# Where GpSimd computes the low part of the first pair of heads in an attention block

## What was changed

In the loop over groups of GpSimd's `batch`, `q_low` of the next group's first pair stood behind the first of the four selects of the second pair. It now stands behind all four, directly in front of `q_low` of the second pair. No other engine's program changes.

```diff
@@ -847,13 +847,11 @@
                     past(b, g, 0, 3)
                     if g + 2 < G:
                         q_sums(b, g + 2, 1)
-                    past(b, g, 1, 0)
-                    if g + 1 < G:
-                        q_low(b, g + 1, 0)
-                    for kc in range(1, TC):
+                    for kc in range(TC):
                         past(b, g, 1, kc)
                     if g + 1 < G:
-                        q_low(b, g + 1, 1)
+                        for p in range(2):
+                            q_low(b, g + 1, p)
```

## The computation

```python
q = (_rmsnorm(x @ wq_a.T, q_a_ln_w) @ wq_b.T).reshape(B, S, H, QHD)
...
scores = jnp.einsum('bqhd,bkhd->bhqk', q_full, k_full) * softmax_scale
causal = jnp.tril(jnp.ones((S, S), dtype=bool))
scores = jnp.where(causal[None, None], scores, jnp.finfo(scores.dtype).min)
attn = jax.nn.softmax(scores, axis=-1)
out = jnp.einsum('bhqk,bkhd->bqhd', attn, v).reshape(B, S, H * VD)
```

## Where the time went without the edit

| | |
|---|---|
| median of 3 runs | 1138.33 us (1137.15 to 1142.36) |
| profiled execution | 1139.45 us, span 1137.7 us, granted clock 0.97 |
| TensorE (PE) busy | 1041.8 us, 92% |
| VectorE (DVE) busy | 646.8 us, 57% |
| ScalarE (ACT) busy | 456.8 us, 40% |
| GpSimd (POOL) busy | 387.2 us, 34% |
| one steady group, 397.71 to 416.59 | 18.88 us, PE busy 18.22, clock 1.00 |
| last maximum of the first pair on DVE in that group ends | 410.11 |

### One profiled run, no edit

The page is one execution under the profiler, slowest core; times in us unless marked ns, Lnnn a source line. Parts: engine busy times, 40 slices in busy tenths (PEclk is TensorE's granted clock), DMA queues, the critical chain, the costliest instruction groups (busy, mean ns, idle before and its releaser), DMA issues.

```text
span 1137.7 us, 18635 instructions
## 1 busy us (share of the span) xinstructions
PE 1041.8 (92%) x5894; PEld 689.4 (61%) x5894; DVE 646.8 (57%) x1921; ACT 456.8 (40%) x847; POOL 387.2 (34%) x436
## 2 busy tenths in 40 slices
PE   7736999999999999999999899999999999999897
PEld 1623555555777665665777565665777665664585
DVE  3743666674746566664736466664745566652522
ACT  0542545542331454552331455553322454551421
POOL 2002654630211555550211546451212555550101
PEclk9756999999999999999999999999999999999999
DMA  9932423330020421211020312121020421201000
GB/s 353 312 93 40 126 69 114 90 114 1 10 28 10 94 47 40 48 49 38 10 29 15 91 38 48 38 57 38 10 29 10 93 47 39 48 12 37 10 1 37
DMA packets 33018, 68.61 MB, mean 60 GB/s; under 512 B 4532, under 2 KB 7604, under 8 KB 31828
## 3 DMA queue, kind: packets, MB, share of 16 engines
q1 hardware_dynamic: 30616, 58.48, 20.4%
q10 hardware_dynamic: 2304, 8.91, 2.2%
HBM read 37.71 MB, written 4.24 MB: 37 GB/s over the span
## 4 chain that ended last, share of the span: by engine, by line
PE 46%; issue 13%; POOL 3%; ACT 2%; DMA 2%; DVE 2%; POOLq 0%; SPq 0%; ACTq 0%; DVEq 0%
PE ps L1200 7%; PE ps L1015 5%; PE ps L1039 5%; PE ps L1006 5%; PE ps L1040 5%; PE ps L1041 5%; PE ps L1054 4%; PE ps L1224 4%; PE ps L1047 3%; PE ps L1102 2%; DMA raw<-st 1%; POOL h_lo L708 1%; ACT pts L917 1%; POOL pts L837 1%; DMA qh<-mrow_sb 1%
## 5 line engine op out<-in xcount | busy, mean ns | idle before, releaser
L1277 DVE CUSTOM_DVE_ANT_0 ps<-ps,mask 128x512 f32<-128x512 f32 (+3 forms) x512 | 237.1, 522 | 139.0 <-PE ps L1015 132.8
L917 ACT ACTIVATE pts<-ps 128x512 f32<-128x512 f32 (+2 forms) x384 | 196.8, 524 | 119.9 <-PE ps L1041 112.3
L837 POOL TENSOR_SCALAR_AFFINE_SELECT pts<-pts 128x256 f32<-128x256 f32 x256 | 106.5, 433 | 234.2 <-ACT pts L917 234.2
L1039 PE MATMUL ps<-qh,k_hi 128*128 128x512 f32 (+2 forms) x384 | 174.3, 454 | 6.2 <-DMA qh<-mrow_sb 5.1
L828 POOL TENSOR_TENSOR ql<-raw,qh 96x1024 fp32r<-96x1024 f32 x64 | 152.6, 2387 | 32.8 <-ACT qh L904 32.7
L1040 PE MATMUL ps<-qh,k_lo 96*128 96x512 f32 (+2 forms) x384 | 138.9, 362 | 0.0
L1041 PE MATMUL ps<-ql,k_hi 96*128 96x512 f32 (+2 forms) x384 | 138.1, 360 | 0.0
L1015 PE MATMUL ps<-k_hi,qh 96*128 96x512 f32 (+3 forms) x512 | 119.2, 336 | 13.4 <-ACT qh L904 11.1
L1102 PE MATMUL ps<-g_sb,ut_sb 128*128 128x512 f32 x256 | 112.8, 594 | 2.6 <-DVE ut_sb L1295 2.6
L1015 PEld LDWEIGHTS ps<-k_hi,qh 96*128 96x128 f32 x512 | 86.8, 191 | 43.0 <-issue 25.3
L1006 PE MATMUL ps<-qnT,wq_sb 128*128 128x512 f32 x192 | 104.0, 632 | 9.1 <-PEq L456 5.5
(11 more groups left out here) (153 smaller groups left out, 1554.4 us busy)
## 6 DMA issues: line engine op xcount, KB each, us to landing
raw<-st SPq DMA_DIRECT2D x96, 256.0 KB, 4.2
wo_g<-wo ACTq DMA_DIRECT2D x8, 1024.0 KB, 4.5
x_sb<-x SPq DMA_DIRECT2D x4, 1024.0 KB, 5.6
x_res<-x SPq DMA_DIRECT2D x4, 1024.0 KB, 5.2
out<-ut_sb SPq DMA_DIRECT2D x16, 256.0 KB, 2.0
gate_raw<-wg SPq DMA_DIRECT2D x1, 2752.0 KB, 23.8
up_raw<-wu SPq DMA_DIRECT2D x1, 2752.0 KB, 13.6
down_raw<-wd SPq DMA_DIRECT2D x1, 2560.0 KB, 16.9
```

Of the source, the lines that this page charges most:

```text
L917: act.activation(p_of(kc, h0, nh), ps_of(kc, nh, i % 3), ACT.Exp, scale=SCALE).then_inc(e_done, 1)
L1039: pe.matmul(o, k_hi[:, k], qh[:, h0:h0 + nh, kc * P:], start=True, stop=False)
L1277: dve.tensor_tensor_reduce(ps[:, bank, off:off + n], ps[:, bank, off:off + n], mask[:, S - n:S], 1.0, NEG, ALU.add, ALU.max, mt[:, h * TC ...
```

## Expected

The prediction took TensorE, 92% busy, to set the time. It subtracted the 17.8 us wait for GpSimd's select from 1138.3, giving 1120.5, and predicted 1121 us, range 1117 to 1128.

## Measured

The edit saved 0.76% of the run time.

The changed kernel takes 1130.38 us in the median (1130.14 to 1131.45, 4 runs), against 1138.8 us before (1137.15 to 1142.36, 4 runs). The ratio is 0.9924, with a 95% interval of 0.9899 to 0.9948: 0.8% faster, or 8.4 us, where 17.8 us had been forecast. 1121 us was predicted, and the range of 1117 to 1128 us does not hold the result. The profiled execution took 1130.26 us, span 1128.5 us.

What follows compares the result with a forecast made beforehand.

Steps and rivals of the forecast that it cites:

- 6.1 us of gain: First batch's share of the forecast 17.8 us: the select wait before the row sums, about 1.0 us per group, goes away.
- TensorE sets the time, and the wait for the select goes away: Whole kernel: TensorE is 92% busy; selects of chunks 1 to 3 run before the row sums want them, removing 0.64 us.
- The wait is worth 17.8 us: TensorE's idle time between the row sums of chunks 0 and 1, 17.8 us in 24 places, all counted as gain.
- The late low parts cost nothing because the next group's scores want them later: GpSimd's low parts end near 411.9 and 414.3; next scores start about 415.95, leaving 4 and 1.7 us, no new wait.
- The maxima also stayed ahead of TensorE: At the transposition behind the row sums, VectorE's last maximum ends at 410.1, some 0.5 us before TensorE would ask.
- What follows on TensorE and VectorE in the group hangs from TensorE's order and moves earlier with it: Rest of each group after the row sums: claimed to move earlier once the 0.64 us wait goes away.
- the way to no gain: TensorE waits as long for VectorE's maxima or second pair's high part; kernel about 1138 us; within 0.5% given 0.05.

## Afterwards

### Why the prediction missed

**The main cause.** Putting the two low parts back to back on GpSimd laid them over two VectorE instructions that only the first batch has in its groups, and that make an eighth of the ternary down weights. Those then took 2.39 and 2.95 us instead of 0.62 and 0.97, VectorE came late to its maxima, and TensorE waited for the maxima in place of GpSimd's select. The new order gained 15.9 us in the last three batches and lost 5.4 us in the first, each tried alone; for the first the forecast had counted 6.1 us of gain. Four kernels show it. With the new order in the last three batches only the kernel took 1123.0 us. With it in the first batch only it took 1144.4 us, against 1138.9 without it anywhere. With the new order everywhere and the ternary instructions moved to an idle stretch of VectorE it took 1112.6 us. With the same move and the old order it took 1134.9 us, so without the clash the order is worth 22.3 us.

In the traces TensorE waited 10.1 us for the maxima over the groups of the first batch, where before the change it had waited 6.1 us for the select. These groups lost 5.7 us: 2.5 us up to the last group but one, by the stalls, and 3.2 us from there to the last group, where TensorE's clock was also granted lower for longer (last section).

**TensorE sets the time, and the wait for the select goes away: right.** The 17.8 us of idle time before the row sums became 0.0.

**The wait is worth 17.8 us: the term was mis-sized.** In a steady group of the second batch 0.64 us were shown idle, and 0.83 us were gained (0.93 in the last batch). The matmul ends in the trace are modelled: the 16 matmuls of two chunks show as 1.07 + 0.85 = 1.92 us when the wait parts them, and as 1.71 us when it does not, so some 0.2 us of the stall were shown as busy time. The distance from the first sums to the transposition behind them (2.48 us before, 1.65 us after) holds all of it. Over three batches the gain was 15.6 us, where the idle times of those batches sum to 11.7 us. This error made the forecast too small by 3.9 us and hid part of the one below.

**The late low parts cost nothing because the next group's scores want them later: right for the consumer, and incomplete.** In the steady group the second low part ended at 419.94; TensorE began the next group's scores at 421.42 and did not wait for it. The maxima also stayed ahead of TensorE there, as forecast: the last of the first pair was done at 415.78, and the transposition began at 416.11. But the sum looked only at who waits for the low parts' results, and not at what runs beside them.

**"What follows on TensorE and VectorE in the group hangs from TensorE's order and moves earlier with it": this step failed, in the first batch.** The group that was read in detail was one of the second batch, and its account was carried to all. The first batch has two more VectorE instructions in each group, and they do not keep their length. The time per group there went from 20.38 to 20.63 us, while the changed kernel with these two instructions moved out of the groups ran at 19.12. The forecast had named the right kind of counter-effect (TensorE waits for VectorE's maxima instead) as the way to no gain, and had not seen that the first batch takes exactly this way.

**How the clash works.** In the changed kernel every ternary instruction that starts within a low part ends after it: the first by 0.4 us, the second by 0.75 us, less than its own length in each case. In the order before, the ternary instructions were under way first, and three selects took 2.05 us instead of 1.14. One by one, in the group at 162 us, these selects took 0.69, 1.05 and 0.40 us: the first two started while a ternary instruction ran and ended 0.27 us after it, and the third started when VectorE was done with both. In all of these cases the one that came second waited. The maxima, which read one operand from PSUM (the matmul results) and one from SBUF (the on-chip memory of the operands), kept their speed under the same low parts: the mean over all of them was 521 ns, against 522 before the change. In the steady group after the change the 512-wide ones took 0.70 to 0.73 us while GpSimd's low parts lasted from 415.23 to 419.94.

```profile
417.88 0.70 DVE L1275 CUSTOM_DVE_ANT_0 ps<-ps,mask 128x512 f32<-128x512 f32 x1 [2.10 <-PE ps L1013]
418.50 0.60 DVE L1275 CUSTOM_DVE_ANT_0 ps<-ps,mask 128x384 f32<-128x384 f32 x1
```

The Trainium skill, page "SBUF — State Buffer", sections "SBUF: two separate sides" and "Who interferes with whom", has a rule for such a clash: VectorE and GpSimd share one pair of SBUF ports as an exclusive lock, held for a whole instruction by whoever starts first, and a VectorE instruction takes part if it runs in a 2-port mode or, against a GpSimd instruction that reads SBUF, if it has two SBUF tensor inputs. The section "Who interferes with whom" of the Trainium skill's page "SBUF — State Buffer" counts `tensor_scalar` among the operations that can enter a 2-port mode. By that rule the second ternary instruction (two SBUF inputs) clashes with the low part, the first (a `tensor_scalar` with one SBUF input) can, and the maxima (one SBUF input, the other from PSUM) do not. The traces agree, with 2.95 us for 0.97, 2.39 us for 0.62, and maxima that kept their time. They show the waiting, and not the ports themselves; no run varied the operands alone, so the ports as the reason are not shown here.

**A further 1.55 us lies behind the first batch's groups, in the granted clock.** The feed-forward stretch of the first batch (from its last row sums to the first ones of the next batch) took 120.54 us in the changed kernel and 118.99 us before. It had a 10 us window at a mean granted clock of 0.83 in the changed kernel's trace and none in the other. The same length appears with the old order (120.52 us with the ternary instructions moved and the old order, and 120.44 us in the second batch of the kernel before), and with the new order in the first batch only the stretch took 118.93 us. So this dip comes and goes with either order. The sum for the traces is then 15.6 - 5.7 - 1.55 = 8.4 us, where the forecast had 11.7 + 6.1 = 17.8.

### What to carry to other kernels

When an instruction of GpSimd is moved, look at what VectorE runs in the new place as well as at who waits for the result. Here two VectorE instructions that found GpSimd at work took three to four times their length, and the profile's page showed it as more busy time with an unchanged count. Read one cycle of every phase of a loop before multiplying a gain by all cycles: here one unrolled batch had work that the others lacked. Size a gap between matmuls by the distance between starts, not by the idle column.

### What the runs showed that was not expected

The last group but one of the first batch paid for a stall twice. In the changed kernel TensorE was busy for only 1.14 of 4 us (250 to 254) behind the stretched ternary instructions, and the granted clock then read 0.50, the lower of the two levels (1.2 GHz), for the next 4 us, and 0.68 for 4 more. The columns are the stretch, its length, busy times of PE, PEld, DVE, ACT and POOL, then the granted clock:

```profile
250.00:254.00 4.00, 1.14 (x5) 0.45 (x4) 3.93 (x14) 1.46 (x3) 0.41 (x1) 0.97 0.00 0
254.00:258.00 4.00, 3.81 (x14) 2.17 (x15) 3.31 (x7) 0.49 (x1) 0.00 (x0) 0.50 0.82 262
258.00:262.00 4.00, 4.00 (x16) 3.40 (x15) 3.38 (x18) 2.56 (x6) 1.22 (x3) 0.68 0.01 3
```

The kernel with the new order and the moved ternary instructions had TensorE busy for 2.92 us at the same place and kept the full clock:

```profile
240.00:244.00 4.00, 2.92 (x18) 1.62 (x17) 2.66 (x6) 1.63 (x5) 0.41 (x1) 1.00 0.16 31
244.00:248.00 4.00, 4.00 (x22) 3.46 (x21) 3.55 (x16) 3.73 (x8) 1.63 (x4) 1.00 0.63 235
```

From the row sums of this group to those of the next it took 34.04 us in the changed kernel, 30.89 us in the kernel before (whose clock read 0.82 and 0.75 in two such windows), and 28.09 us in both kernels with the ternary instructions moved, where the clock read 1.00 throughout. Both parts count: against those two kernels the changed one had TensorE idle for 2.8 us more and busy for 3.2 us more with the same matmuls, and the kernel before 1.1 and 1.7 us more. This is why moving the instructions was worth 2.8 us in this one group even with the old order.
